# Two float32r pieces in place of three bf16 pieces for the scores, on halves of the TensorE rows

**Profile.** The page is one execution under the profiler, slowest core; times in us unless marked ns, Lnnn a source line. Parts: engine busy times, 40 slices in busy tenths (PEclk is TensorE's granted clock), DMA queues, the critical chain, the costliest instruction groups (busy, mean ns, idle before and its releaser), DMA issues. The chain is left out here.

```text
span 4120.5 us, 84183 instructions
## 1 busy us (share of the span) xinstructions
PE 3683.7 (89%) x26160; PEld 1862.4 (45%) x26161; DVE 2798.1 (68%) x5184; ACT 2011.7 (49%) x2781; POOL 377.3 (9%) x485
## 2 busy tenths in 40 slices
PE   5799999999947899977999999999999998478998
PEld 3344445454434566533333333333333332345665
DVE  4587878787683222465898889888988986932223
ACT  3355656565502233155566666666666665012331
POOL 0100000000204100500000000000000002050005
PEclk7799999999968999988899999999999999799999
DMA  4412111212021211223011100001100000222114
GB/s 143 123 47 64 58 54 57 66 56 65 19 84 59 70 61 61 84 93 94 22 27 32 28 25 25 25 27 33 27 25 25 25 25 14 77 72 64 61 62 128
DMA packets 181130, 227.50 MB, mean 55 GB/s; under 512 B 46385, under 2 KB 145466, under 8 KB 180506
## 3 DMA queue, kind: packets, MB, share of 16 engines
q1 hardware_dynamic: 155112, 169.19, 13.7%
q0 software_dynamic: 17776, 52.84, 4.0%
q10 hardware_dynamic: 7874, 0.57, 0.1%
HBM read 125.88 MB, written 96.08 MB: 54 GB/s over the span
## 5 line engine op out<-in xcount | busy, mean ns | idle before, releaser
L950 DVE TENSOR_REDUCE mxB<-MB 128x1 f32<-128x512 f32 x2048 | 1304.2, 684 | 176.3 <-PE MB L821 165.0
L924 ACT ACTIVATE PRB<-SB 128x1024 f32<-128x1024 f32 x1024 | 992.2, 1021 | 538.5 <-PE SB L845 538.4
L950 DVE TENSOR_REDUCE mxA<-MA 128x1 f32<-128x512 f32 (+3 forms) x1280 | 708.2, 604 | 185.0 <-PE MA L821 104.9
L924 ACT ACTIVATE PRA<-SA 128x1024 f32<-128x1024 f32 (+1 forms) x576 | 531.3, 974 | 394.1 <-PE SA L845 223.7
L821 PE MATMUL MB<-KSB,QSB 114*128 114x512 bf16 x2048 | 647.3, 391 | 61.2 <-issue 27.4
L877 PE MATMUL OB<-PRB,VhB 128*32 128x256 f32 x8192 | 553.8, 388 | 0.0
L845 PE MATMUL SB<-QSB,KSB 116*128 116x512 bf16 x2048 | 534.8, 383 | 5.2 <-DMA QSB<-nmTB 4.6
L821 PE MATMUL MA<-KSA,QSA 96*128 96x512 bf16 (+3 forms) x1280 | 369.2, 359 | 68.6 <-DVE mxA L950 33.9
L821 PEld LDWEIGHTS MB<-KSB,QSB 114*128 114x128 bf16 x2048 | 166.6, 98 | 438.2 <-DVE mxB L950 237.8
L877 PEld LDWEIGHTS OB<-PRB,VhB 128*32 128x32 f32 x8192 | 214.9, 109 | 304.5 <-issue 209.5
L877 PE MATMUL OA<-PRA,VhA 128*32 128x256 f32 (+1 forms) x5376 | 338.3, 345 | 0.0
(11 more groups left out here) (293 smaller groups left out, 3837.7 us busy)
## 6 DMA issues: line engine op xcount, KB each, us to landing
QSA<-q_pieces SPq DMA_DIRECT2D x192, 64.0 KB, 2.2
KSA<-k_pieces SPq DMA_DIRECT2D x192, 64.0 KB, 2.2
QSB<-q_pieces SPq DMA_DIRECT2D x192, 64.0 KB
KSB<-k_pieces SPq DMA_DIRECT2D x192, 64.0 KB
slots_in<-zeros POOLq DMA_DIRECT2D x15, 640.0 KB, 5.3
XN_allA<-slots_in SPq DMA_DIRECT2D x72, 128.0 KB, 2.0
slots_out<-XN_allA SPq DMA_DIRECT2D x72, 128.0 KB, 1.7
XN_allB<-slots_in SPq DMA_DIRECT2D x72, 128.0 KB, 2.0
```

The costliest lines, as they stand in the source:

```text
L924: nc.scalar.activation(PR[(us * NS + x) % NP][:, lo:], SP_[x % 2][:, lo:], ACT.Exp)\
L950: nc.vector.tensor_reduce(mx[us % NB][:, qt, c:c + 1], MP[(us * NC + j) % BANKS][:, 0:w], AX.X, ALU.max)\
```

**Starting point.**

- time, median of 3 runs: 4121.78 us
- the profiled execution: time, span: 4121.99 us, 4120.5 us
- granted TensorE clock, mean: 0.945
- busy: TensorE: 3683.7 us (89%)
- busy: VectorE: 2798.1 us (68%)
- busy: ScalarE: 2011.7 us (49%)
- VectorE, maxima of layer B, 2048 of 512 columns: 1304.2 us, 684 ns each
- VectorE, maxima of layer A, 1280: 708.2 us, 604 ns each
- ScalarE, exponentials of layer B / A: 992.2 us / 531.3 us
- DMA, mean over the span: 55 GB/s

**Computes.**

```python
# layer A: causal, 16 heads of 16
qkv = layernorm(x) @ c_attn_kernel.T + c_attn_bias
scores = einsum('bqhd,bkhd->bhqk', q * 16 ** -0.5, k) + causal_bias
out = einsum('bhqk,bkhd->bqhd', softmax(scores), v)
# layer B: not causal, with three more channels per head
q_stp = q @ Wqs.T + bqs ; k3 = k @ Wks.T + bks ; v3 = v @ Wvs.T + bvs
scores = (einsum('bhqd,bhkd->bhqk', q, k) + einsum('bhqc,bhkc->bhqk', q_stp, cross(k3, v3))) * temp
# after each attention layer: top-2 of 8 experts of 512 hidden units, and one shared expert
```

**Modification.** q and k are kept as two pieces of type float32r, which hold 12 significant bits each, and three products of pieces stand for one float32 product. The contraction has 48 rows in layer A (50 with the maxima's rows) and 57 in layer B (59). Every operand stands twice in SBUF, from partition 0 and from partition 64, and matmuls take the two halves in turn: the maxima chunks by the parity of their number, the scores by which 512 columns they write. Each half has its own semaphore. The bf16 causal masks are added by two 64-row matmuls instead of one of 128 rows. In `project` one rounding of ScalarE and one subtraction of VectorE per tile are gone. The transposed maxima are stored by eight transfers instead of four, the operands of a unit by 12 (layer A) and 24 (layer B) instead of 12 and 18. To make room in SBUF, the experts' `w2` is no longer loaded in the units but in each layer's `route`.

```diff
-Q_PIECE = [0, 0, 0, 1, 1, 2]
-K_PIECE = [0, 1, 2, 0, 1, 0]
+NPIECE = 2
+Q_PIECE = [0, 0, 1]
+K_PIECE = [0, 1, 0]
+ROWS = P // 2
...
-        PC = [sb(f"PC{tag}{i}", [P, 3, G], BF16, st) for i in range(NPC)]
+        PC = [sb(f"PC{tag}{i}", [P, NPIECE, G], F32R, st) for i in range(NPC)]
...
-                    nc.vector.tensor_tensor(R[k % 2][0:rows, :], Y[k % 2][0:rows, :], PC[k % NPC][0:rows, 0, :],
-                                            ALU.subtract).then_inc(s["r_ready"], 1)
...
-                    nc.vector.tensor_tensor(PC[k % NPC][0:rows, 2, :], R[k % 2][0:rows, :], PC[k % NPC][0:rows, 1, :],
+                    nc.vector.tensor_tensor(PC[k % NPC][0:rows, 1, :], Y[k % 2][0:rows, :], PC[k % NPC][0:rows, 0, :],
                                             ALU.subtract).then_inc(s["p2_ready"], 1)
...
-                    nc.scalar.copy(PC[k % NPC][0:rows, 1, :], R[k % 2][0:rows, :]).then_inc(s["p1_ready"], 1)
...
-    NR = 6 * HD + (6 * C3 if extra else 0)
+    NR = 3 * HD + (3 * C3 if extra else 0)
...
-        QS = [sb(f"QS{tag}{i}", [P, S], BF16, st) for i in range(NB)]
-        KS = [sb(f"KS{tag}{i}", [P, S], BF16, st) for i in range(NB)]
+        QS = [sb(f"QS{tag}{i}", [P, S], F32R, st) for i in range(NB)]
+        KS = [sb(f"KS{tag}{i}", [P, S], F32R, st) for i in range(NB)]
...
+                for g in range(2):
+                    row = ROWS * g + NR
+                    rows = QS[buf][row:row + NM, hf * HALF:(hf + 1) * HALF].bitcast(F32).rearrange("r (t i q) -> r t i q", i=4, q=32)
+                    for i in range(4):
+                        sp.dma_start(rows[:, :, i, :], nmT[pos][32 * i:32 * i + 8 * NM, :])\
+                            .then_inc(nm_rows[pos], 16)
...
                 pe.wait_ge(s["max_read"], u * NC + j + 1)
-                last = nc.tensor.matmul(MP[bank][:, 0:w], QS[buf][0:NR, qt * P:(qt + 1) * P],
-                                        KS[buf][0:NR, c * G:c * G + w], start=True, stop=not diag)
+                g = j % 2
+                rows, part = slice(ROWS * g, ROWS * g + NR), slice(ROWS * g, ROWS * (g + 1))
+                last = nc.tensor.matmul(MP[bank][:, 0:w], QS[buf][rows, qt * P:(qt + 1) * P],
+                                        KS[buf][rows, c * G:c * G + w], start=True, stop=not diag)
                 if diag:
-                    last = nc.tensor.matmul(MP[bank][:, w - P:w], big["identB"][:, :], big["maskQ"][:, :],
-                                            start=False, stop=True)
-                last.then_inc(s["max_ready"], 1)
+                    for a in range(2):
+                        last = nc.tensor.matmul(MP[bank][:, w - P:w], big["halvesI"][part, a, :],
+                                                big["halvesQ"][part, a, :], start=False, stop=a == 1)
+                last.then_inc(max_ready[g], 1)
...
-                        last = nc.tensor.matmul(SP_[x % 2][:, a:z], KS[buf][0:NR + NM, kt * P:(kt + 1) * P],
-                                                QS[buf][0:NR + NM, q:q + z - a], start=True, stop=not here)
+                        rows, part = slice(ROWS * c, ROWS * c + NR + NM), slice(ROWS * c, ROWS * (c + 1))
+                        last[c] = nc.tensor.matmul(SP_[x % 2][:, a:z], KS[buf][rows, kt * P:(kt + 1) * P],
+                                                   QS[buf][rows, q:q + z - a], start=True, stop=not here)
...
-                dve.wait_ge(s["max_ready"], u * NC + j + 1)
+                dve.wait_ge(max_ready[j % 2], u * (NC // 2) + j // 2 + 1)
...
+            w2=sb(f"w2{tag}", [P, EX, HT, D], F32, st),
...
+        @block.sync
+        def _(sp):
+            sp.dma_start(r["w2"][:, SH, :, :], io["L0_ffn_sw2"].rearrange("(k p) d -> p k d", p=P))\
+                .then_inc(r["shared_w2_in"], 16)
+            for e in range(NE):
+                sp.dma_start(r["w2"][:, e, :, :], io["L0_ffn_rw2"][e].rearrange("(k p) d -> p k d", p=P))\
+                    .then_inc(r["routed_w2_in"], 16)
```

More of the change, by code:

```diff
@@ L9 @@
 BF16 = mybir.dt.bfloat16
+F32R = mybir.dt.float32r
 ALU = mybir.AluOpType
@@ L107, in build @@
             maskQ=sb("maskQ", [P, P], BF16),
+            halvesI=sb("halvesI", [P, 2, P], BF16),
+            halvesK=sb("halvesK", [P, 2, P], BF16),
+            halvesQ=sb("halvesQ", [P, 2, P], BF16),
             before=sb("before", [P, P], BF16),
@@ L120, in build @@
         w1_blocks = big["w1"][:, 0:NE, :, :].rearrange("p e k h -> p (e k) h")
-        w2_blocks = big["w2"][:, 0:NE, :, :].rearrange("p e k d -> p (e k) d")
         w1_given = io["L0_ffn_rw1"].rearrange("e (k p) h -> p (e k) h", p=P)
-        w2_given = io["L0_ffn_rw2"].rearrange("e (k p) d -> p (e k) d", p=P)
-        assert NE * KD == TURNS + 1 and NE * HT == 2 * (TURNS + 1)
+        assert NE * KD == TURNS + 1
         def load_blocks(pool, n):
             pool.dma_start(w1_blocks[:, bass.ds(n, 1), :], w1_given[:, bass.ds(n, 1), :]).then_inc(ffn_loaded, 16)
-            pool.dma_start(w2_blocks[:, bass.ds(2 * n, 2), :], w2_given[:, bass.ds(2 * n, 2), :]).then_inc(ffn_loaded, 16)
         def side_loads(pool, turn):
@@ L227, in _ @@
                 sp.dma_start(X3[:, g * GT:(g + 1) * GT, :], x_view[:, g * GT:(g + 1) * GT, :]).then_inc(x_loaded, 16)
+            sp.wait_ge(ident_made, 2)
+            sp.wait_ge(masks_made, 3)
+            for whole, halves in (("identB", "halvesI"), ("maskK", "halvesK"), ("maskQ", "halvesQ")):
+                for g in range(2):
+                    for a in range(2):
+                        sp.dma_start(big[halves][ROWS * g:ROWS * (g + 1), a, :], big[whole][ROWS * a:ROWS * (a + 1), :])\
+                            .then_inc(halved, 16)
             sp.wait_ge(turned_out, 8)
@@ L232, in _ @@
             sp.wait_ge(kept, 32)
+            sp.wait_ge(halved, 16 * 12)
             sp.wait_ge(x_loaded, 16 * NG)
@@ L597, in _ @@
                         rows = XR
-                    sp.dma_start(dst.rearrange("b k r t -> r (b k) t"), PC[k % NPC][0:rows, :, :]).then_inc(stored[k % NPC], 16)
+                    sp.dma_start(dst.rearrange("b k r t -> r (b k) t"), PC[k % NPC][0:rows, :, :].bitcast(F32)).then_inc(stored[k % NPC], 16)
             for n in range(NPC):
@@ L655, in units @@
     NS, NC, PAIRS = len(steps), len(chunks), len(at)
-    assert NS % 2 == 0 and BODY % NB == 0 and BODY * NS % NP == 0 and BODY * NC % BANKS == 0
+    assert NC % 2 == 0 and NS % 2 == 0 and BODY % NB == 0 and BODY * NS % NP == 0 and BODY * NC % BANKS == 0
     H1 = sum(1 for x in steps if x[0] == order[0])
@@ L675, in units @@
         nm = [sb(f"nm{tag}{i}", [P, 8], F32, st) for i in range(2)]
-        nmp = [sb(f"nmp{tag}{i}", [P, 32], BF16, st) for i in range(2)]
-        nmT = [sb(f"nmT{tag}{i}", [P, 32], BF16, st) for i in range(2)]
+        nmp = [sb(f"nmp{tag}{i}", [P, 32], F32R, st) for i in range(2)]
+        nmT = [sb(f"nmT{tag}{i}", [P, 32], F32, st) for i in range(2)]
         SP_ = [pb(f"S{tag}{i}", [P, HALF], st) for i in range(2)]
@@ L681, in units @@
         s = {n: sem(f"{n}{tag}") for n in (
-            "ones_made", "vh_preset", "mx_preset", "vh_ready", "scores_ready", "exp_done", "max_ready", "max_read",
+            "ones_made", "vh_preset", "mx_preset", "vh_ready", "exp_done", "max_read",
             "pv_done", "o_copied", "o_stored", "bias_added")}
+        scores_ready = [sem(f"scores_ready{tag}{i}") for i in range(2)]
+        max_ready = [sem(f"max_ready{tag}{i}") for i in range(2)]
         nm_link = [sem(f"nm_link{tag}{i}") for i in range(2)]
@@ L717, in _ @@
             for i in range(NB):
-                pool.memset(KS[i][96:, :], 1.0).then_inc(s["ones_made"], 1)
+                for g in range(2):
+                    pool.memset(KS[i][ROWS * g + 32:ROWS * (g + 1), :].bitcast(F32), 1.0).then_inc(s["ones_made"], 1)
             def copy_values(u, us, _turn):
@@ L745, in load_unit @@
             b, h = u // H, u % H
[L746 to L760, removed]
+            for side, dst, pieces in (("q", QS, Q_PIECE), ("k", KS, K_PIECE)):
+                for g in range(2):
+                    for n, piece in enumerate(pieces):
+                        src = scratch[side][bass.ds(b, 1), piece:piece + 1, bass.ds(h * HD, HD), :]
+                        row = ROWS * g + n * HD
+                        sp.dma_start(dst[buf][row:row + HD, :].bitcast(F32), src.rearrange("b k r t -> (b k r) t"))\
+                            .then_inc(loaded[buf], 16)
+                    if extra:
+                        for n, piece in enumerate(pieces):
+                            src = scratch[side + "x"][bass.ds(b, 1), piece:piece + 1, bass.ds(h * C3, C3), :]
+                            row = ROWS * g + 3 * HD + n * C3
+                            sp.dma_start(dst[buf][row:row + C3, :].bitcast(F32), src.rearrange("b k r t -> (b k r) t"))\
+                                .then_inc(loaded[buf], 16)
         @block.sync
         def _(sp):
-            sp.wait_ge(s["ones_made"], NB)
```

(42 more changed lines are left out.)

66 lines of the change are left out of this document (21 added, 45 removed).

**Forecast.** TensorE was taken to bound both layers' units, VectorE close behind and the limit after the change. 4122 - 90 (layer B) - 90 (layer A) - 10 (project) + 7 (transfers) gave about 3940 us, range 3850 to 4150.

**After the run.** The edit cost 1.0% of the run time.

The changed kernel took 4160.83 us, the median of 5 runs (4158.32 to 4178.23); its ratio to the kernel before is 1.0103, 95% interval 1.0076 to 1.0131. It is slower by 1%. The span of the profiled execution grew by 37.0 us, from 4120.5 to 4157.5 us.

What follows compares the result with a forecast made beforehand.

Steps and rivals of the forecast that it cites:

- VectorE as the new limit in both layers: Units of both layers: TensorE's need falls to about 1.9 us a pair, so VectorE limits; 90 us gained in each.
- The two 64-row halves overlap: Score and maxima matmuls of the units: condition, with bf16 column speed, for 1.84 us a pair becoming about 0.92.
- The strongest way to slower: Float32r at half bf16 speed, plus 0.2 us on some 800 pairs: about 4280 us; slower by over 0.5%: 0.21.
- The 1.84 us of scores and maxima become 0.92, and VectorE sets the pair at 2.59: Layer B's pair of steps: 2.84 us before; TensorE would need about 1.9, VectorE's four maxima 2.59.
- The term of 90 us for layer B: Layer B's units: 0.25 us over 512 pairs, 128 us, less the making of the maxima, about 90 us gained.
- Layer A could give 90 us: Layer A's units, some 900 us: VectorE at 82% could give 160, cut to 90 us for uneven diagonal steps.
- VectorE's busy share of 82%: Layer A's units: VectorE busy 82% beside TensorE's 97%, taken to allow 160 us, of which 90 us was forecast.
- float32r as fast as bf16: Score and maxima matmuls: assumed a float32r matmul streams a column as fast as bf16, 0.22 us for 512 columns.
- hide, for 5 to 10 us: Doubled operand transfers and later w2 loads hide behind the units and route, costing 5 to 10 us; summed as 7.
- loses 10 us: Project: a copy and a subtraction fewer per tile, 10 us gained.
- would cut the gain too: A lower granted clock on a less busy TensorE would cut the gain; no size given.

**Why the prediction was wrong.**

The prediction was 3940 us, from VectorE as the new limit in both layers. Measured were 4160.8 against 4121.8 before, a loss of 1%. Put in place of its terms, what was measured adds up: layer B's units gave 32.3 us for 90, layer A's lost 43.6 where 90 were to be gained, project gave 0.8 for 10, and the first transfers cost 25.5 for 7, together 36 us more than before.

**The main cause of the loss.** Layer A's units took 1001.6 us in place of 958.0, because TensorE's granted clock fell to its half more often: 0.91 in the mean in place of 0.97, about 180 us of the stage at 1.2 GHz in place of about 57 (twice the missing share, times the length). At the full clock a unit takes 28.44 us, as before (28.54); at 0.80 the same instructions take 32.85, which is 4.4 us more for about 13 us at 1.2 GHz. At that rate the 123 us more cost about 41 us, an estimate, of the 43.6 lost.

**What makes the clock fall: half of the rows, and a wait.** That the clock depends on how many of the 128 rows the matmuls put to work was shown by kernels without overlap. With the bf16 kernel cut to three products, on 48 to 59 rows, the whole took 5928.4 us, with layer B's units at 0.50 throughout, while TensorE was busy 99% of them. With float32r and both copies contracted at once, on 112 to 123 rows, the clock was 0.97 and the whole 4383.6 us; the same float32r matmuls on 48 to 59 rows, one at a time, ran at 0.50 to 0.53 and took 6623.8. In the changed kernel the halves overlap for part of the time only, and there a wait decides. Once a unit, while VectorE makes the maxima, TensorE waits 1.02 us for a PSUM bank, and 16 of the 21 falls in layer A begin within 2 us behind that wait; 4 more begin where the loop turns. With VectorE's four small instructions spread over later chunks the wait was 0.65 us, the falls were 13, 8 of them behind it, the clock 0.94 and the units 968.0 us. With half of the values moved ahead of the last chunks it was about 0.23 us, and no fall followed it. On more rows no fall followed a longer wait: the kernel before waited 0.85 us at this place on 96 and 98 rows, and float32r without overlap on 112 and 114 rows waited 0.70 us. So in layer A it takes both, matmuls on half of the rows and the wait.

What stays open is which of the half-row matmuls matter. In layer A 560 of 1280 maxima chunks and 632 of 1280 score matmuls start more than 60 ns from any other, and the masks are 64-row matmuls one behind the other on the same half. In layer B 1174 of 2048 maxima and 270 of 2048 score matmuls start alone, at 0.96; with the values moved it was 1721 score matmuls, still at 0.96. So the number of lone starts doesn't set the clock by itself, and no run left the masks whole in the changed kernel.

The Trainium skill, "TensorE: Matmul & The Clock Gate", section "What's actually happening", says that the clock is set by how busy TensorE has been recently. The trace agrees for the stages where it waits (0.76 to 0.78 in the first 200 us), but busy time as the profile counts it doesn't decide: 99% busy went with 0.50 on 57 rows, and 98% with 0.97 on 121. Here the measurement decides.

**"The two 64-row halves overlap": right.** Four score matmuls take 0.47 us in place of 0.87, the two of a pair mostly start 1 to 5 ns apart. The strongest way to slower, float32r at half the bf16 speed, didn't happen. The Trainium skill, "TensorE: Matmul & The Clock Gate", section "Why this matters for your kernels", states that matmuls of few rows run side by side in distinct row groups and start within 4 ns; the trace agrees to 1 ns, with 1 to 5 ns for most pairs.

**"The 1.84 us of scores and maxima become 0.92, and VectorE sets the pair at 2.59": failed.** Only the scores were halved. The maxima wait for PSUM banks that VectorE frees one after the other, so in the second half of a pair of steps the second chunk starts 0.47 us after the first, alone. Summed from start to start in a unit of layer B at the full clock, the scores went from 13.8 to 7.9 us, but the maxima with their waits from 15.7 to 20.4. A pair of steps takes 2.70 us, against 2.84 before and 2.48 us of VectorE's work. The term of 90 us for layer B was 32.3.

**"Layer A could give 90 us": failed.** It gave 0.1 us a unit at the full clock, and then the clock fell: the term was a loss of 43.6 us. VectorE's busy share of 82% was read as room for the whole stage to shrink. In a unit at the full clock the scores gave back 2.1 us, but the causal masks, two 64-row matmuls one behind the other in place of one of 128 rows, took 1.8 us more (4.8 in place of 3.0), and the maxima with their waits for banks did not get shorter (8.2 after 8.0). The prediction had no term for the masks; no run changed them alone in the changed kernel.

**float32r as fast as bf16: nearly, and the gap counts.** Without overlap and with all rows, float32r made a unit longer by 3.7 us in layer A and 3.2 in layer B at the full clock; the changed kernel, with the overlap and the doubled masks, took back 3.8 and 4.3. The prediction had no term for this. The weight load took 98 ns with bf16 and about 190 to 200 with float32r. The Trainium skill, "TensorE: Matmul & The Clock Gate", section "Weight-path perf modes — Fast Weight Load (FWL) and DoubleRow", says that the fast weight load is off for FP32 input; the trace agrees in the loads' length, and no run here tells whether it is that mechanism, nor whether the longer unit comes from the loads.

**Transfers "hide, for 5 to 10 us": mis-sized.** They hide during the units but not ahead of them: TensorE's wait for the first operands grew by 6.9 us in layer A and 18.6 in layer B, 25.5 in all. No run tells how much of this is the bytes and how much the number of transfers.

**Project "loses 10 us": failed.** The copy and the subtraction that went are ScalarE's and VectorE's work; the stage stayed at 94.6 us in layer A (94.5 before) and 148.5 in layer B (149.4).

**The clock** stood in the prediction only as something that "would cut the gain too", with no price, and was tied to a less busy TensorE, not to rows. It is the largest step that failed: the falls cost about 41 us by the estimate above, on top of the gain that layer A didn't have.

**What to carry to other kernels.**

Before cutting the contraction of a matmul to half the rows, ask whether the halves will always run in pairs: a half that runs alone saves no time, and here kernels in which every such matmul ran alone fell to the half clock and took 44% to 61% longer. A wait for a PSUM bank between two partners breaks the pair. Count what the split adds, as the masks here. Read the page's clock line stage by stage, for a stage with more busy work than another can have the lower clock, and look for the wait just ahead of each fall. A neighbour's busy share of 82% is no promise of 18% to gain: look at which of the two waits for the other, and over how many buffers.

**What the runs showed of the hardware.**

- The granted clock followed the rows at work, not the busy time: bf16 score and maxima matmuls of 57 and 59 rows, TensorE busy 99% (2765.6 of 2789.4 us), clock 0.50; float32r matmuls of 121 and 123 rows, busy 98%, clock 0.97; float32r of 57 and 59 rows, one at a time, busy 99%, clock 0.50.
- A short wait brought the clock down only where the matmuls around it used half of the rows: 16 falls behind waits of at least 1.0 us and 8 behind waits of 0.65 us on 48 and 50 rows, none behind waits of 0.70 us on 112 and 114 rows or of 0.85 us on 96 and 98.
- Fewer falls can be longer ones. In the kernel with the values on both sides of the chunks the clock fell only five times in layer A's units, but each fall lasted 24 to 48 us, single units took 38.7 to 46.2 us at 0.55 to 0.68 where 29.0 was the rule, and its runs lay up to 8% apart.
- A float32r matmul is one record with one weight load, where a float32 matmul is two of each; 512 columns took 0.23 us from one to the next at the full clock, on 59 rows as on 123.
